# Graph network on 12,500 nodes: order of work and step distances of four node phases, own PSUM banks for one transpose, score columns stored with their rows

## What was changed

In four plans the order of functions and the lags are different. The transpose of `zN` in the phase after the message pass goes to banks 2 and 7 instead of 0 and 1, and is copied out by two ScalarE instructions. In the phase after the second sage pass, the `h` rows and the two columns (ones, source score) are put together in one tile `hS` of 66 columns (ScalarE copies `h` into it) and stored by one DMA; the target scores are transposed by TensorE into bank 7, copied by ScalarE to `tT` (10 x 128) and stored as 10 rows of 512 bytes instead of 1280 elements of 4 bytes.

```diff
--- before.py
+++ after.py
@@ -324,6 +324,11 @@
                 ins = pe.transpose(psT[:, q * P:(q + 1) * P], rows_of(q), ident[:])
             return ins
 
+        def turned_z(q, n):
+
+            b = (2, 7)[q // 4]
+            return ps[:, b, (q % 4) * P:(q % 4 + n) * P]
+
         def wide_bias(n, tiles):
 
             return bias[n][:].rearrange("p (o d) -> p o d", o=1).broadcast_to([P, tiles, D])
@@ -351,9 +356,10 @@
                 accS = pair("accS", [2 * D, GQ * P] if take in ("sage1", "sage2") else [D + 1, GT * P]) if take not in (None, "prop") else None
                 zN, zT, rN = (pair("zN", [P, GT, D]), pair("zT", [2 * D, GQ * P]), pair("rN", [P, GT, D + 1])) if take == "msg" else (None,) * 3
                 tN = pair("tN", [P, GT, D]) if take in (None, "sage1", "sage2", "soft") else None
-                tS, sN = pair("tS", [P, GT, 1]), pair("sN", [P, GT, 2])
+                tS, tT = pair("tS", [P, GT]), pair("tT", [GT, P])
+                hS = pair("hS", [P, GT, D + 2]) if take == "sage2" else None
                 rest = rN if take == "msg" else xc
-                src_of = {"hN": hN, "tN": tN, "rN": rN, "tS": tS, "sN": sN}
+                src_of = {"hN": hN, "tN": tN, "rN": rN, "hS": hS}
 
                 def done(ins, step):
                     if step not in steps:
@@ -381,7 +387,9 @@
                     def f(sp, g, s, turn):
                         after(sp, step, g)
                         hold(sp)
-                        with nc.allow_non_contiguous_dma("a column of scores"):
+                        if buf == "tT":
+                            sp.dma_start(table[bass.ds(g * (GT * P), GT * P), :].rearrange("(t p) o -> t (p o)", p=P), tT[s][:]).then_inc(out_sem[k][s], 16)
+                        else:
                             sp.dma_start(node_rows(table, g), group_of(T, g)[:, :, 0:cols] if buf == "T" else src_of[buf][s][:, :, 0:cols]).then_inc(out_sem[k][s], 16)
                     return f
 
@@ -516,13 +524,13 @@
 
                 def v_scores(dve, g, s, turn):
                     v_own(dve, g, s, turn)
-                    rows_left(dve, 1, s, turn)
-                    rows_left(dve, 2, s, turn)
+                    after(dve, "dst_turned", g, 2)
+                    after(dve, "h_row", g)
                     hold(dve)
                     for b, t0, n in parts:
-                        dve.tensor_copy(sN[s][:, t0:t0 + n, 1:2], tiles_of(SECOND + b, n, D, D + 1))
-                        dve.tensor_copy(tS[s][:, t0:t0 + n, :], tiles_of(SECOND + b, n, D + 1, D + 2))
-                    done(dve.memset(sN[s][:, :, 0:1], 1.0), "row")
+                        dve.tensor_copy(hS[s][:, t0:t0 + n, D + 1:D + 2], tiles_of(SECOND + b, n, D, D + 1))
+                        dve.tensor_copy(one(tS[s][:, t0:t0 + n]), tiles_of(SECOND + b, n, D + 1, D + 2))
+                    done(dve.memset(hS[s][:, :, D:D + 1], 1.0), "row")
 
 
                 def a_sums(act, g, s, turn):
@@ -541,6 +549,8 @@
                     if any(r[1] == "hN" for r in rows):
                         rows_left(act, 0, s, turn)
                     after(act, "turned", g, 2)
+                    if take == "sage2":
+                        after(act, "h_row", g, 2)
                     if take == "prop":
                         after(act, "rest", g, 2)
                     done(act.activation(hN[s][:, :, 0:D], xc[s][:], ACT.Square), "square")
@@ -561,7 +571,8 @@
                 def a_zT(act, g, s, turn):
                     after(act, "z_turned", g)
                     after(act, "upd", g, 2)
-                    done(act.activation(zT[s][:], psT[:, 0:GQ * P], ACT.Copy), "zT")
+                    act.activation(zT[s][:, 0:4 * P], turned_z(0, 4), ACT.Copy)
+                    done(act.activation(zT[s][:, 4 * P:GQ * P], turned_z(4, GQ - 4), ACT.Copy), "zT")
 
                 def a_hT(act, g, s, turn):
                     after(act, "turned", g)
@@ -600,9 +611,11 @@
 
                 def p_z_turned(pe, g, s, turn):
                     after(pe, "z", g)
-                    after(pe, "hT", g, 1)
+                    after(pe, "zT", g, 1)
                     hold(pe)
-                    done(turn_pairs(pe, lambda q: zN[s][:, 2 * q:2 * q + 2, :].rearrange("p h d -> p (h d)")), "z_turned")
+                    for q in range(GQ):
+                        ins = pe.transpose(turned_z(q, 1), zN[s][:, 2 * q:2 * q + 2, :].rearrange("p h d -> p (h d)"), ident[:])
+                    done(ins, "z_turned")
 
                 def p_upd(pe, g, s, turn):
                     after(pe, "zT", g)
@@ -611,10 +624,7 @@
 
                 def p_turned(pe, g, s, turn):
                     after(pe, "h", g)
-                    if take == "msg":
-                        after(pe, "zT", g)
-                    else:
-                        after(pe, "hT", g, 1)
+                    after(pe, "hT", g, 1)
                     hold(pe)
                     done(turn_pairs(pe, lambda q: hN[s][:, 2 * q:2 * q + 2, :].rearrange("p h d -> p (h d)")), "turned")
 
@@ -628,6 +638,22 @@
                     after(pe, {None: "dst_row", "sage2": "row"}.get(take, "kept"), g, 1)
                     n, m = {None: ("upd", D), "prop": ("r1", D), "sage1": ("r2", D), "sage2": ("own", SPAN)}[take]
                     done(paired_products(pe, hT[s], n, m, SECOND), "own")
+
+                def p_dst_turn(pe, g, s, turn):
+                    after(pe, "row", g)
+                    after(pe, "dst_taken", g, 1)
+                    hold(pe)
+                    done(pe.transpose(ps[0:GT, 7, 0:P], tS[s][:], ident[:]), "dst_turned")
+
+                def a_h_row(act, g, s, turn):
+                    after(act, "h", g)
+                    rows_left(act, 0, s, turn)
+                    done(act.activation(hS[s][:, :, 0:D], hN[s][:], ACT.Copy), "h_row")
+
+                def a_dst_take(act, g, s, turn):
+                    after(act, "dst_turned", g)
+                    rows_left(act, 1, s, turn)
+                    done(act.activation(tT[s][:], ps[0:GT, 7, 0:P], ACT.Copy), "dst_taken")
 
                 def p_src(pe, g, s, turn):
                     after(pe, "src_row", g, 1)
@@ -2084,10 +2110,10 @@
             for t, v in group_columns:
                 sp.dma_start(t[:, bass.ds(g * GP, GP), :], by_group(v, 0, NGR - 1)[:, bass.ds(g * GP, GP), :]).then_inc(ld_groups, 16)
 
-        phase("enter", None, {"v": [(0, "xc"), (0, "var"), (1, "own"), (0, "h"), (1, "dst_row")],
-                              "a": [(0, "square"), (0, "std"), (1, "src_row"), (0, "hT")],
-                              "p": [(1, "own"), (1, "src"), (0, "turned"), (1, "dst")]},
-              [(msg_src, "rowsrc", D, "src_row", 1), (msg_dst, "tN", D, "dst_row", 1)], early=load_rests, beside=load_pieces)
+        phase("enter", None, {"v": [(0, "xc"), (2, "own"), (0, "var"), (0, "h"), (2, "dst_row")],
+                              "a": [(0, "square"), (0, "std"), (1, "hT"), (2, "src_row")],
+                              "p": [(2, "own"), (2, "src"), (2, "dst"), (0, "turned")]},
+              [(msg_src, "rowsrc", D, "src_row", 2), (msg_dst, "tN", D, "dst_row", 2)], early=load_rests, beside=load_pieces)
 
 
         work = acc[:, 4 * C * TPC:]
@@ -2215,9 +2241,9 @@
         edge_cols.close()
         tables = ExitStack()
         T = tables.enter_context(nc.sbuf_tensor("T", [P, NT, 3 * (D + 1)], BF16))
-        phase("after_msg", "msg", {"v": [(4, "rest"), (2, "xc"), (1, "z"), (2, "var"), (2, "h"), (3, "wh"), (1, "x_msg"), (3, "norm2"), (4, "lo")],
-                                   "a": [(2, "square"), (2, "std"), (0, "sums"), (2, "hT"), (1, "zT"), (4, "mid"), (3, "wh_square"), (3, "norm"), (3, "hi")],
-                                   "p": [(1, "mean"), (2, "turned"), (1, "z_turned"), (3, "own"), (1, "upd")]},
+        phase("after_msg", "msg", {"v": [(2, "xc"), (1, "z"), (2, "var"), (4, "rest"), (2, "h"), (3, "wh"), (3, "norm2"), (4, "lo"), (1, "x_msg")],
+                                   "a": [(2, "square"), (2, "std"), (0, "sums"), (1, "zT"), (4, "mid"), (3, "wh_square"), (3, "norm"), (2, "hT"), (3, "hi")],
+                                   "p": [(1, "mean"), (3, "own"), (1, "z_turned"), (2, "turned"), (1, "upd")]},
               [(att, "T", 3 * (D + 1), "pieces", 4)])
         att_slots()
         chunks_kept = ExitStack()
@@ -2244,10 +2270,10 @@
                 if part:
                     dve.memset(chunk_dst[0:part, whole, :], -4.0 * P).then_inc(s_masked, 1)
 
-        phase("after_att", "prop", {"v": [(1, "xc"), (1, "var"), (2, "rest"), (2, "own"), (1, "h"), (2, "lo")],
-                                    "a": [(1, "square"), (1, "std"), (2, "mid"), (1, "hi"), (1, "hT")],
-                                    "p": [(2, "own"), (1, "turned")]},
-              [(sage_rows, "T", 3 * D, "pieces", 2)])
+        phase("after_att", "prop", {"v": [(0, "xc"), (1, "rest"), (2, "own"), (0, "var"), (1, "lo"), (0, "h")],
```

(11 more changed lines are left out.)

## The computation

```python
h = relu(layernorm(x)); x = x + mlp_message_net(h, edge_attr, src, dst)       # gather, MLP, segment sum, MLP
h = relu(layernorm(x)); x = x + signed_attention(h, edge_index, w, w2)         # cosine scores of Wh rows, segment sum
h = relu(layernorm(x)); x = x + sage(sage(h))                                  # two mean aggregations, relu each
h = relu(layernorm(x))
e = leaky_relu(h[src] @ a_src + h[dst] @ a_dst)                                # one score column per side
ex = exp(e - segment_max(e, dst)[dst])
hm = segment_sum(ex * h[src], dst) / segment_sum(ex, dst)
x = x + relu(concat(h, hm) @ lin_w.T + lin_b)
```

## Baseline

| what | us |
|---|---|
| median of three runs | 8605.94 (8601.61 to 8608.28) |
| the profiled execution's own time | 8599.76 |
| its span in the profile | 8598.0 |
| TensorE busy | 6683.0 (78%) |
| VectorE busy | 6743.3 (78%) |
| ScalarE busy | 3142.4 (37%) |
| GpSimd busy | 4299.0 (50%) |
| mean granted TensorE clock | 0.82 of full |

### One profiled run, no edit

The page is one execution under the profiler, slowest core; times in us unless marked ns, Lnnn a source line. Parts: engine busy times, 40 slices in busy tenths (PEclk is TensorE's granted clock), DMA queues, the critical chain, the costliest instruction groups (busy, mean ns, idle before and its releaser), DMA issues. The chain is left out here.

```text
span 8598.0 us, 246320 instructions
## 1 busy us (share of the span) xinstructions
PE 6683.0 (78%) x82992; PEld 5865.8 (68%) x82992; DVE 6743.3 (78%) x18115; ACT 3142.4 (37%) x6071; POOL 4299.0 (50%) x3956
## 2 busy tenths in 40 slices
PE   3777566666648999999968999699964777777776
PEld 3444566666548999999967888688853555555555
DVE  5999555555548999999978888688865888888886
ACT  1000111111126666666645666466631111111111
POOL 2888777777700000000004666266634777777774
PEclk7666899889959999999978999899985555565555
DMA  6322444444313333333323343234436222222222
GB/s 95 47 44 44 109 110 110 107 110 110 98 39 112 97 97 96 98 97 97 96 62 104 102 103 101 78 101 103 102 64 40 54 53 54 53 54 53 54 53 45
DMA packets 742088, 697.61 MB, mean 81 GB/s; under 512 B 421094, under 2 KB 547046, under 8 KB 741496
## 3 DMA queue, kind: packets, MB, share of 16 engines
q1 hardware_dynamic: 614008, 539.53, 24.3%
q0 software_dynamic: 126704, 150.92, 10.0%
q10 hardware_dynamic: 912, 0.20, 0.0%
HBM read 639.58 MB, written 50.66 MB: 80 GB/s over the span
## 5 line engine op out<-in xcount | busy, mean ns | idle before, releaser
L837 POOL DMA_INDIRECT soft_G<-soft,soft_idx x1568 | 1479.7, 944 | 541.1 <-issue 473.5
L1800 POOL DMA_INDIRECT sage_chunk_rows<-sage_rows,chunk_src x672 | 1049.0, 1561 | 681.0 <-PE ps L1835 405.6
L837 POOL DMA_INDIRECT msg_G<-msg_src,msg_idx x1176 | 1110.5, 944 | 365.1 <-issue 353.6
L1844 ACT ACTIVATE sage_G<-ps 128x384 bf16<-128x384 f32 (+1 forms) x2100 | 1018.0, 485 | 675.3 <-PE ps L1855 674.0
L692 POOL MEMSET acc<- 96x1280 f32 x30 | 34.4, 1163 | 2354.0 <-POOLq L2231 2118.2
L1773 DVE TENSOR_SCALAR sage_ohd<-iota,sage_cols 128x256 bf16<-128x256 bf16 x4116 | 917.2, 285 | 195.7 <-PE ps L1867 193.8
L1855 PE MATMUL ps<-T,sage_ohT 128*128 128x192 bf16 x8232 | 1041.9, 248 | 30.5 <-DVE sage_ohT L1767 29.4
L1867 PE MATMUL ps<-sage_G,sage_ohd 128*128 128x192 bf16 x8232 | 1020.2, 245 | 0.0
L1647 PE MATMUL ps<-att_far,att_ohT 128*128 128x65 bf16 x15582 | 927.6, 194 | 102.9 <-DVE att_ohT L1586 52.7
L1647 PE MATMUL ps<-acc,att_ohT 128*128 128x65 bf16 x15582 | 923.8, 194 | 3.5 <-issue 3.4
L1647 PEld LDWEIGHTS ps<-att_far,att_ohT 128*128 128x128 bf16 x15582 | 680.7, 98 | 152.9 <-DVE att_ohT L1586 71.9
(11 more groups left out here) (484 smaller groups left out, 14278.8 us busy)
## 6 DMA issues: line engine op xcount, KB each, us to landing
sage_rows<-srow SPq DMA_DIRECT2D x336, 320.0 KB, 3.5
acc<-pair_rows SPq DMA_DIRECT2D x196, 448.0 KB, 3.8
att_rows<-pair_rows SPq DMA_DIRECT2D x147, 448.0 KB, 3.8
msg_edge<-edge_attr SPq DMA_DIRECT2D x196, 256.0 KB
msg_row<-dst_rows SPq DMA_DIRECT2D x196, 256.0 KB
soft_row<-dst_rows SPq DMA_DIRECT2D x196, 256.0 KB
soft_G<-soft,soft_idx POOLq DMA_INDIRECT x1568
sage_rows<-srow SPq DMA_DIRECT2D x84, 288.0 KB, 3.4
```

The source lines that it names most:

```text
L837: eng.indirect_dma_start(B["G"][h][:, j, :], None, src_table, bass.IndirectOffsetOnAxis(ap=B["idx"][h][:, j:j + 1], axis=0)).then_inc(gath ...
L1800: pool.indirect_dma_start(chunk_rows[n % 2][:, j, :], None, sage_rows, bass.IndirectOffsetOnAxis(ap=chunk_src[:, n, j:j + 1], axis=0)).the ...
L1844: act.activation(G[s % RING][:, 0:m, :], ps[:, s % RING, 0:m * 3 * D].rearrange("p (c n) -> p c n", c=m), ACT.Copy).then_inc(S["taken"], 1)
```

## Timing with the edit

Run time went down by 1.6%.

| | before | after |
|---|---|---|
| median of four runs, us | 8603.78 (8600.65 to 8608.28) | 8470.83 (8463.07 to 8474.77) |
| ratio, 95% interval | | 0.9844 [0.9827, 0.9861] |
| profiled execution, us | 8599.76 | 8473.46 |

What follows compares the result with a forecast made beforehand. In the four touched phases VectorE was taken to have the most work and to wait between its steps. The terms -14 -44 +9 -48 summed to -97, so 8509 us, range 8480 to 8545.

Steps and rivals of the forecast that it cites:

- five terms of the sum: Touched phases: before message pass -14, after it -44, after attention +9, after second sage -48; rest of kernel zero.
- the one for the phase after the attention pass: Phase after the attention pass: about 2 us of waiting per group, less some 1 us of present waits: plus 9.
- TensorE after the message pass: Phase after the message pass: TensorE, busy 98 us at clock 0.57, becomes the limit before VectorE is full; 44 us back.
- VectorE before it: Phase before the message pass: 49 us of VectorE idle, products now a step behind, three sharing a bank pair; 14 us back.
- one was too small: Phase after the second sage pass: long store rows and new order bring a group near VectorE's 7 to 8 us; 48 back.
- the zero for the rest: Edge passes and set-up keep their instructions, so no change in time was given to them.
- Behind the phase 12 us were forecast: After the second sage pass: of 16.6 us before the soft pass starts, following the scores' stores, 12 come back.
- its 36: Inside the phase after the second sage pass: 36 us taken back of 73 us VectorE idle.

## Review

### Why the prediction missed, and by which steps

The kernel became faster by 133 us (8603.78 to 8470.83 us) where 97 us were forecast. The direction and the general idea (VectorE's waits in the node phases are filled by other groups' work) were right. Of the five terms of the sum, the one for the phase after the attention pass had the wrong sign, because the distance between a product and its reader was misread. Two had the wrong next limit (TensorE after the message pass, VectorE before it), one was too small, and the zero for the rest did not hold either.

**The main cause.** The work was not reduced (VectorE busy 6743.3 and 6741.1 us); VectorE's waits for TensorE's products went away. Two phases carry nearly all: after the message pass 196.5 to 141.4 us, after the second sage pass 152.4 to 89.4 us. The VectorE group that waited most in each, before (attention product, then mean product; the last numbers are the idle time before the group in us and what ended it),

```profile
L508 DVE TENSOR_TENSOR after_msg_rN<-ps,bias_att 128x384 f32<-128x384 f32 (+1 forms) x20 | 8.9, 487 | 51.1 <-PE ps L318 51.1
...
L411 DVE TENSOR_TENSOR after_sage_tN<-ps,rdeg 128x384 f32<-128x384 f32 (+1 forms) x20 | 8.9, 486 | 47.9 <-PE ps L318 47.9
```

and after:

```profile
L516 DVE TENSOR_TENSOR after_msg_rN<-ps,bias_att 128x384 f32<-128x384 f32 (+1 forms) x20 | 8.8, 484 | 1.2 <-PE ps L318 1.2
...
L419 DVE TENSOR_TENSOR after_sage_tN<-ps,rdeg 128x384 f32<-128x384 f32 (+1 forms) x20 | 8.7, 478 | 16.9 <-PE ps L318 16.9
```

After the message pass it is the order: with the new order and the old shared banks the phase took 146.4 us, and VectorE waited 1.2 us for the attention product; with the old order and the banks apart it took 184.6 us, and VectorE waited 41.4 us, 4.7 to 4.9 in a group, for a product that stood behind two transposes on TensorE.

After the second sage pass 17 us of both waits (47.9 and 16.9) lie before the phase's first group, so inside it the wait for mean products fell from 31 us to nothing. VectorE's wait for the squares fell from 11.8 to 0.2 us, that for the score stores from 8.4 to nothing, and the idle time behind the phase from 16.6 to 6.2: together 61 of the 63 us. Order and stores were two limits close together here, and neither half of the change is worth much alone: the new order with the small stores took 134.4 us, the new stores with the old order 146.7 us, both 89.4 us. Gains of 18.0 and 5.7 us alone became 63.0 together. The 5.7 is not clean, since in the old order the new transpose of the scores stood ahead of the mean product on TensorE.

**Step: after the attention pass, forecast +9, measured -12.0.** This is the failed step: it is off by 21 us, the most of all, and in sign. The forecast let VectorE read the own product (the product of a group's own `h`) one step behind that `h`, and found 2 us of waiting per group. The plan in the diff reads it two steps behind (lag 2 for `own` on VectorE, lag 1 on TensorE, lag 0 for `h`). With VectorE's lag for `own` alone set to 1 in the changed kernel, VectorE waited 2.36 us for the product, a group took 8.2 us and the phase 92.6 us, even a little more than the forecast's 89.5. The price of the wait was sound; the lag was misread. In the real plan the reading comes 9 us after the start of its `h`, and VectorE is busy 59 of 73 us, against 60 of 84 before.

**Step: after the second sage pass, forecast -48, measured -63.0.** A term of the sum was mis-sized. Behind the phase 12 us were forecast, and the idle time before the soft pass fell from 16.56 to 6.19 us, 10.4. Inside it, 36 us were forecast and 52.6 came. A group fell from 11.5 to 6.9 us, which makes 41.8 us from the first group to the last, and VectorE's two waits of 3.7 and 4.8 us for the score stores behind the start of the last group are gone. The forecast of 7 to 8 us a group gives 35 to 45 us for ten groups against the old 11.5, so its 36 is the low end of that, with nothing for the waits at the end. It also did not see that the stores were a limit inside the phase: with the three small stores put back and the new order kept, the phase took 134.4 us, 45 more. The traffic of the phase before, and of the one after,

```profile
DMA packets 39165, 5.05 MB, mean 32 GB/s; under 512 B 38912, under 2 KB 38912, under 8 KB 39159
```

```profile
DMA packets 13429, 4.94 MB, mean 53 GB/s; under 512 B 13092, under 2 KB 13192, under 8 KB 13424
```

is nearly the same data in a third of the packets, and the DMA engines' busy share fell from 0.86 of 158 us to 0.20 of 94. The Trainium skill, "DMA: Bandwidth & Descriptors", section "Rules for kernel authors", says that a last dimension which is not contiguous is lowered to one descriptor per element, and advises to rearrange it. The trace agrees for the store of one target score per node, and the other two stores also sent one packet per node: 1,280 nodes in each of three stores and ten groups are 38,400 of the 39,165 packets.

**Step: after the message pass, forecast -44, measured -55.1.** The forecast had TensorE, busy 98 us at a granted clock of 0.57, become the limit before VectorE is full. It did not: the granted clock rose to 0.68, TensorE's busy time fell to 87 of 141.4 us, and a group came down to 11.0 us, near VectorE's own 10 us of work (99.8 us busy in ten groups). The separate banks for the turned `z` are a small part: with the banks shared the phase takes only 5.0 us more.

**Step: before the message pass, forecast -14, measured -4.9.** In five more kernels with the same new phase here its end came 8.6 to 11.6 us earlier than before, so -4.9 is the small end of a range, and the forecast was too high by 2 to 9 us. The forecast looked at VectorE and the products. The phase carries 104,500 DMA packets. By stretch, in the kernel after:

```profile
64.00:84.00 20.00, 13.32 (x103) 11.57 (x102) 16.20 (x31) 6.96 (x15) 0.00 (x0) 1.00 0.92 139
84.00:104.00 20.00, 11.00 (x65) 10.47 (x65) 8.43 (x17) 3.75 (x8) 0.00 (x0) 0.79 0.84 116
104.00:124.00 20.00, 5.82 (x30) 5.66 (x30) 2.01 (x5) 0.77 (x2) 0.00 (x0) 0.59 0.91 120
```

VectorE is through with most of its work by 104 us, while the DMA share (last but one number) stays at 0.84 to 0.92, and the timeline has waits for stores:

```profile
103.35 0.89 DVE L507 TENSOR_TENSOR enter_tN<-ps,acc 128x384 f32<-128x384 f32 x2 [6.21 <-DMA msg_dst<-enter_tN]
```

With 20 load pieces (13,000 packets) moved out of the phase it ended at 112.9 us, instead of 129.2 in the changed kernel and 122.5 to 125.5 in the five others (one run, which cannot tell the packets from the time that the sync engine takes to issue them). The compute did become shorter by 10 us (VectorE's last instruction of the phase started at 111.5 instead of 121.4 us), and the tail of loads and stores behind it longer by 5. The profile before already had the sign, a DMA share of 0.75 over the phase.

**Step: everything else at zero, measured +8.6.** The message pass with its set-up took 2232.8 us before and 2241.2 after, the other untouched stages moved by 1.3 us at most. Its code is the same. The pass's costliest TensorE group, before and then after:

```profile
L945 PE MATMUL ps<-msg_OH,msg_msg 128*65 128x128 f32 x3136 | 471.4, 314 | 346.8 <-ACT msg_msg L990 346.6
```

```profile
L971 PE MATMUL ps<-msg_OH,msg_msg 128*65 128x128 f32 x3136 | 484.4, 320 | 347.0 <-ACT msg_msg L1016 346.2 <-issue 0.6
```

shows matmuls 2% longer on average. The stage is longer in all seven profiles of kernels with the new phase in front of it (2239.5 to 2251.6 us) than in the one profile of the kernel before. Whether the earlier phase leaves the pass in another rhythm with TensorE's clock, or one profile of before was merely at the short end, was not tested and stays open.

Sum of the profile's differences, stage by stage: -4.9 + 8.4 - 55.1 + 1.0 - 12.0 - 1.3 - 63.0 + 0.5 = -126.4 us, the difference of the spans.

### What to carry to other kernels

In a software pipeline read the lag of the producer and of the consumer from the plan of each engine before pricing a reordering: here one step more or less between a product and its reader is worth 24 us in a phase of 68. Ask on which product VectorE waits, and what stands ahead of that product on TensorE without being needed for it: a new order that puts the product ahead of two transposes was worth 50 us in a phase of 196. Before calling an engine's order the limit, ask what the phase's DMA share is; two limits that lie close together hide each other, and each fix alone looks small (18 and 6 us) where both are worth 63. A forecast of the rate per group leaves out the waits behind the start of the last group (8.4 us here); add them as a term of their own.

### What the runs showed of the hardware that was not expected

In three of the four touched phases TensorE's granted clock rose as the gaps were closed (in the first it stayed at 0.85). After the second sage pass the same ten products took both times below in the kernel after,

```profile
6364.49 1.38 PE L318 MATMUL ps<-two_l,after_sage_accS 128*128 128x128 f32 x10 [0.42 <-DVE after_sage_tN L419]
...
6371.90 2.50 PE L318 MATMUL ps<-two_l,after_sage_accS 128*128 128x128 f32 x10 [0.22 <-DVE after_sage_tN L419]
```

The granted clock was 1.00 from 6364 to 6367 us, and 0.50 from 6371.5 to 6374.5. Ahead of the first stretch TensorE was busy 5.7 of 7 us; shortly before the second it had idled 3.1 us. The mean over the phase rose from 0.59 to 0.66. The Trainium skill, "TensorE: Matmul & The Clock Gate", Part 1, gives the clock gate two states, 1.2 and 2.4 GHz; the two granted clocks agree, and two durations that differ by a factor of 1.8 for one instruction fit them.

Stores of 4 and 8 bytes per node, 15 KB in each group beside 320 KB of rows, kept the DMA engines busy 0.98 of a phase of 134 us at only 26 GB/s. With nearly the same data in rows of 264 and 512 bytes the share was 0.10 of 147 us (old order) and 0.20 of 94 us (new order), so the small stores and not the rows fill the queues.
